# Value products placed four steps behind their round, and stand-in products in the last 46 steps

### What is the reference?

```python
x = x + attention(layernorm(x))   # causal softmax over 2048 keys, 16 heads of 16
x = x + ffn(layernorm(x))         # 256 -> 1024, butterfly, gelu, butterfly, 1024 -> 256
x = x + mixer(layernorm(x))       # decayed running sum, gate, two 256 x 256 products
x = x + ffn(layernorm(x))         # the same weights again

def attention(x):
    q, k, v = x @ W_q, x @ W_k, x @ W_v           # split into heads
    s = where(causal, -inf, q @ k.T)
    return (softmax(s / sqrt(16)) @ v) @ W_o + b_o
```

### What does the change do?

In the plan every round's value products now come four steps behind the round's last tile. Before, full rounds came two steps behind (three for a group's first), rounds on the diagonal three (four for the first group's), wedges and corners three. The group's copy of `p_out` stays four steps behind the corner, which is now the corner's own step. In the last unit's steps that have no peak, TensorE issues two products of 512 columns into banks that nobody reads, in the places of the peak's.

```diff
     LEAD = 46
+    LATE = 4
...
                 last = len(self.tiles) - 1
-                late = 2 + (kind == "diag") + (kb == 0)
-                self.add("pv", last + late, (g, kind, kb, last - 1, rounds, masked))
+                self.add("pv", last + self.LATE, (g, kind, kb, last - 1, rounds, masked))
...
-            self.add("pv", last + 3, (g, "wedge", 4 * g + 1, last - 1, rounds, masked))
+            self.add("pv", last + self.LATE, (g, "wedge", 4 * g + 1, last - 1, rounds, masked))
...
-            self.add("pv", c + 3, (g, "corner", 4 * g + 2, c, rounds, masked))
+            self.add("pv", c + self.LATE, (g, "corner", 4 * g + 2, c, rounds, masked))
             rounds += 1
-            self.add("o_copy", c + 4, (g, rounds))
+            self.add("o_copy", c + self.LATE, (g, rounds))
...
+            def keep_warm(par):
+                pe.matmul(p_m[:, par], q_op[1][half(par, PROD), 0, 0:P], k_op[1][half(par, PROD), 0, 0:BLK],
+                          start=True, stop=True, skip_group_check=True)
+
             def step(u, z, s, before, after):
                 peaks = [(v, (z + rel) % 2, j) for v, rel, j in ST.peak_due(s, u, after)]
+                alone = u == UNITS - 1 and not peaks and s < N
+                if alone and s == N - ST.LEAD:
+                    wait(pe, peak_taken, N * UNITS)
                 for v, y, j in peaks:
                     peak_mask(v, y, j)
                 if 0 <= s < N:
                     score_bank(u, z, s, 0)
                 for v, y, j in peaks:
                     peak_bank(v, y, j, 1)
+                if alone:
+                    keep_warm(1)
                 if 0 <= s < N:
                     score_bank(u, z, s, 1)
                 for v, y, j in peaks:
                     peak_bank(v, y, j, 0).then_inc(peak_ready, 1)
+                if alone:
+                    keep_warm(0)
                 for v, rel, *what in ST.due("pv", s, u, before, after):
                     values_product(v, (z + rel) % 2, *what)
```

### Where does the old version spend its time?

The page is one execution under the profiler, slowest core; times in us unless marked ns, Lnnn a source line. Parts: engine busy times, 40 slices in busy tenths (PEclk is TensorE's granted clock), DMA queues, the critical chain, the costliest instruction groups (busy, mean ns, idle before and its releaser), DMA issues. The chain is left out here.

```text
span 2787.8 us, 49412 instructions
## 1 busy us (share of the span) xinstructions
PE 2552.5 (92%) x18392; PEld 1586.9 (57%) x18392; DVE 2098.7 (75%) x3086; ACT 1712.9 (61%) x3167; POOL 560.8 (20%) x1208
## 2 busy tenths in 40 slices
PE   3798899999999999999999999859999999999999
PEld 2675333333333333333433333259999988888888
DVE  6667899889988898898889888045455477677774
ACT  4342477777777777777777777734444454445543
POOL 0111111211121112121211121142333311211111
PEclk7897799999999999999999999979999999999999
DMA  6594320332023113312320220421111000000000
GB/s 152 186 297 160 55 49 20 61 61 48 21 59 63 39 30 59 63 21 48 59 59 20 53 59 14 126 102 41 36 46 39 24 1 16 16 24 16 16 16 24
DMA packets 116444, 160.39 MB, mean 58 GB/s; under 512 B 42155, under 2 KB 75694, under 8 KB 110062
## 3 DMA queue, kind: packets, MB, share of 16 engines
q1 hardware_dynamic: 102750, 152.73, 21.6%
q10 hardware_dynamic: 13456, 4.50, 0.8%
HBM read 94.14 MB, written 61.34 MB: 56 GB/s over the span
## 5 line engine op out<-in xcount | busy, mean ns | idle before, releaser
L1046 ACT ACTIVATE prob<-p_score 128x512 f32<-128x512 f32 x2176 | 1141.8, 602 | 399.3 <-PE p_score L1070 396.6
L998 DVE TENSOR_REDUCE part_max<-p_peak 128x2 f32<-128x1024 f32 x896 | 1063.0, 1217 | 117.3 <-PE p_peak L1103 112.5
L1070 PE MATMUL p_score<-q_op,k_op 50*128 50x512 f32 (+3 forms) x2560 | 853.4, 419 | 67.8 <-DVE part_max L998 27.2
L1103 PE MATMUL p_peak<-k_op,q_op 48*128 48x512 f32 (+3 forms) x2560 | 861.9, 436 | 13.1 <-DVE part_max L998 10.4
L1070 PEld LDWEIGHTS p_score<-q_op,k_op 50*128 50x128 f32 x2560 | 402.7, 187 | 578.8 <-DVE part_max L998 313.1
L1126 PE MATMUL p_out<-prob,v_op 128*32 128x512 f32 (+3 forms) x5120 | 595.8, 547 | 22.9 <-ACT o_t L1052 22.9
L1103 PEld LDWEIGHTS p_peak<-k_op,q_op 48*128 48x128 f32 x2560 | 398.1, 191 | 28.7 <-DVE part_max L998 24.1
L1624 PE MATMUL d_y<-down_half,d_hidden 128*128 128x256 f32 x3072 | 381.7, 284 | 2.6 <-DVE d_hidden L1400 2.6
L1612 PE MATMUL d_h<-d_x_t,up_half 128*128 128x512 f32 x1536 | 371.4, 399 | 11.6 <-DVE d_x_t L1395 5.9
L1624 PEld LDWEIGHTS d_y<-down_half,d_hidden 128*128 128x128 f32 x3072 | 370.7, 189 | 4.0 <-DVE d_hidden L1400 3.1
L1612 PEld LDWEIGHTS d_h<-d_x_t,up_half 128*128 128x128 f32 x1536 | 286.5, 189 | 85.1 <-ACT d_gelu L1519 12.3
(11 more groups left out here) (123 smaller groups left out, 2141.9 us busy)
## 6 DMA issues: line engine op xcount, KB each, us to landing
q_op<-q_parts SPq DMA_DIRECT2D x96, 256.0 KB, 6.4
k_op<-k_parts SPq DMA_DIRECT2D x96, 256.0 KB, 6.4
q_parts<-a_parts SPq DMA_DIRECT2D x32, 512.0 KB, 4.1
k_parts<-a_parts SPq DMA_DIRECT2D x32, 512.0 KB, 5.9
ctx<-o_t SPq DMA_DIRECT2D x64, 256.0 KB, 3.9
x_early<-in_L_attn_a_x SPq DMA_DIRECT2D x16, 512.0 KB, 6.5
num<-ctx SPq DMA_DIRECT2D x64, 128.0 KB
inv_rows<-inv SPq DMA_DIRECT2D x64, 128.0 KB
```

The source lines that it names most:

```text
L998: dve.tensor_reduce(part_max[:, g, 2 * p:2 * p + 2, at], tile, AX.X, ALU.max)\
L1046: act.activation(prob[:, i % ST.PBUF, par, :], p_s[:, ST.place(z, s, par)], ACT.Exp, scale=SCALE)\
L1070: return pe.matmul(out[:, at:at + n], k_op[z][half(par, ROWS), p, kb * P:(kb + 1) * P], q_op[z][half(par, ROWS), p, q0:q0 + n], start=True ...
L1103: return pe.matmul(bank[:, at:at + n], q_op[y][half(par, PROD), p, q0:q0 + P], k_op[y][half(par, PROD), p, key:key + n], start=start, stop ...
```

### What were the times without the change?

| what | value |
| --- | --- |
| time, median of 3 runs | 2797.7 us (2782.36 to 2798.76) |
| profiled execution, its time | 2789.61 us |
| profiled execution, its span | 2787.8 us |
| TensorE busy, share of the span | 92% |
| VectorE busy | 75% |
| ScalarE busy | 61% |
| VectorE maxima of 1024 elements (line 998) | 896 of 1217 ns |

### What was expected?

TensorE was taken to set the attention's pace, busy 93.5 of 100 us, with VectorE close at 90.1. From 2797.7 us, 30 for group-end waits and 2.5 for stand-ins came off: 2765 us, between 2744 and 2785.

### Did it help?

The kernel now needs 1.6% less time.

The changed kernel took 2745.64 us (median of 4 runs, 2743.79 to 2748.51) against 2795.38 us for the kernel before on the same chip: a ratio of 0.9837 with a 95% interval of 0.9807 to 0.9866. The medians lie 49.7 us apart. The profiled execution took 2748.51 us with a span of 2746.8 us, 41.0 us under the span of the profiled execution before, which was shorter than that kernel's median.

What follows compares the result with a forecast made beforehand.

Steps and rivals of the forecast that it cites:

- The wait for the copy: At group ends, TensorE's 0.48 us wait for ScalarE's copy of old sums, ahead of the first value products, should go.
- The way in which the time was to end on the other side: ScalarE stands still at the copy, handing TensorE 0.5 us per group: 32 us, or 2830 us; slower by over 1%: 0.07.
- What VectorE would take back: Waits for maxima in the attention: VectorE, almost as busy, takes back some of at most 45 us, leaving 30 us.
- The 0.22 us for an exponential: At group ends, TensorE's wait with two rounds' products close together; even distances of two steps should remove it, 64 groups.
- The stand-ins: In the last 46 steps they fill gaps, change no pace, and may keep away the half-clock stretch: about 2.5 us.

### Why was the prediction right, and where its terms were off?

The main cause. The time fell by 1.6% because TensorE, which sets the pace of the attention, lost waits at the ends of groups: the main stage, from the first exponential to the last masked maximum, went from 1443.0 to 1403.2 us. Two things did it, and they overlap: ScalarE's copy of `p_out` is done before the new group's first value products want the bank, and the even distances shorten the waits for VectorE's maxima. With the stand-in products in every kernel, so that the last steps are alike, the four orders took (old and even stand for the places of the value products before and after the change; the copy is that of `p_out`):

| | copy a step later (TensorE waits) | copy in the corner's step |
| --- | --- | --- |
| old, uneven places of the value products | 2787.9 us | 2758.4 us |
| even places | 2765.5 us | 2745.6 us |

The copy's place is worth 29.5 us on the old order and 19.9 us on the even one; even places are worth 22.3 us with the wait and 12.7 us without; both together 42.2 us. The kernels of the table did not all run on the same chip; the kernel before ran beside each, with medians from 2792.4 to 2795.4 us, so differences of some 3 us in it say nothing.

The forecast and luck. The prediction named two waits of TensorE at the end of each group, 0.48 us for the copy and 0.22 us for an exponential, counted 64 x 0.70 = 45 us at most and took 30 us of it, with 2.5 us more for the stand-ins: 2765 us. The measured 2745.64 us lie only 1.6 us above the lower end of its range. The wait for the copy was the right mechanism. But it stood in 48 groups and not in 64, 22.9 us in all, as TensorE's waits before say (us in total, times, longest):

```profile
PE p_out L1126 <- ACT o_t L1052: 22.9, 48, 0.5
```

The other wait stayed, and where the prediction let VectorE take something back, the waits for it fell by about as much as the copy's wait. That these errors left the time inside the range is in part luck.

The wait for the copy. The prediction said that TensorE's 0.48 us ahead of a group's first value products would go because these come one step later. They did: idle time ahead of value products fell from 22.9 us to nothing. When the copy alone was put a step later in the changed kernel, the wait came back, 28.3 us in 59 waits between 300 and 1700 us, and the kernel took 19.9 us more. The way in which the time was to end on the other side, that ScalarE stands still at the copy for the corner's products, did not happen. Ahead of its 64 copies (line 1052) it stood idle for 1.8 us in all, twice:

```profile
its engine sat idle before it (us, times) until:
  PE p_out L1126: 1.8, 2
```

What VectorE would take back. This is the term that was mis-sized. I counted 30 of at most 45 us, since VectorE, busy 90 of 100 us, would turn part of the gain into waits for maxima; the main stage gained 39.8 us. The waits for maxima did not grow, they fell: on the page from 27.2 to 16.7 us ahead of scores and from 14.9 to 2.9 us ahead of the masks' products. An engine that is busy 90% on the mean can still be waited for in bursts. Under the old order the value products of two rounds lay three steps apart at two places: ahead of the diagonal round's products in most groups, and behind the corner's where a unit ends. There TensorE ran ahead and met a maximum that was not done. The timeline of the whole main stage before has 0.78 us in 15 groups and about 0.4 us in some 30 at the first place, and 0.42 us in 15 at the second, some 30 us in all; the changed kernel has no two rounds so far apart. At other places of a group's end products lay only one step apart, and VectorE idled for a peak: 112.5 us in all ahead of its 1024-element maxima (line 998) before, 76.4 us after. With even places its busy share rose to 92 of 100 us and TensorE's waits for it fell. Only the placing does this: with the stand-ins and the earlier copy but the old places, TensorE still had 24.4 and 11.6 us of these waits between 300 and 1700 us. The depth does not matter: the changed kernel with the value products three steps behind, in place of four, took 2747.4 us. How the placing shortens the waits is read from the timelines; that it does is shown by these runs.

The 0.22 us for an exponential. I put it down to two rounds' products that stood close together and let it go in 64 groups. It stayed: the changed kernel's timeline still has it, with 0.20 us, and between 400 and 1600 us of the span TensorE waited for an exponential 47 times against 52, 9.8 us against 10.9. This part of the 0.70 us per group was wrong; the fall of the waits for maxima, 22.5 us on the page, stood in its place.

The stand-ins. The prediction held that these products, which nobody reads, change no pace and give 2.5 us by keeping the clock. In the two profiled executions the last stretch, from the last masked maximum to the last copy, did fall by 3.3 us, and put into the kernel before alone they moved its time by 0.2%, with an interval that reaches 1. But the term was read from one execution, in which the clock was at half for only about 7 us in one piece. Without them the changed kernel took 21.5 us more: the granted clock fell to 0.50 some 23 us behind the last maximum and stayed there for some 57 us, so that the last stretch took 83.1 in place of 63.3 us. The kernel before with its copy a step earlier, also without stand-ins, had 80.3 us there. So without stand-ins the stretch took 66.6, 80.3 and 83.1 us in the profiled executions of three kernels, and with them 63.3 to 66.6 us in those of five, of which the two longest had a short fall of the clock at the beginning. They are not a gain of a fixed size; they take away a loss that varies. The times bear this out: with the stand-ins alone, ten executions lay between 2786.6 and 2793.6 us, and thirteen of the kernel before beside them between 2783.2 and 2821.6 us.

The clock in the last stretch. In all three kernels without stand-ins the granted clock fell 21 to 23 us behind the start of the last masked maximum, and TensorE had been busy about 4.1 of 5 us until then. In the changed kernel without them no gap ahead of the fall was above 0.49 us. What differs is how long the fall lasted. The kernel before was back at 1.00 after some 7 us, ran 34 us at the same 4.1 of 5 us, and fell again for the last 3 us. With its copy a step earlier it was back after some 13 us and fell again some 7 us later, to the end of the stretch, as these stretches of 5 us show (busy time of TensorE, its weight loads, VectorE, ScalarE and GpSimd, each with its count, then the granted clock and two columns of DMA):

```profile
1740.00:1745.00 5.00, 4.74 (x30) 1.61 (x26) 0.00 (x0) 3.14 (x7) 0.00 (x0) 0.50 0.75 241
1745.00:1750.00 5.00, 4.82 (x21) 0.85 (x21) 0.00 (x0) 2.04 (x5) 0.00 (x0) 0.62 1.03 353
1750.00:1755.00 5.00, 4.28 (x24) 1.27 (x24) 0.25 (x1) 3.93 (x9) 0.00 (x0) 1.00 0.55 193
1755.00:1760.00 5.00, 4.29 (x14) 1.17 (x13) 0.00 (x0) 3.10 (x7) 0.00 (x0) 0.56 0.03 3
```

The changed kernel, with stand-ins, was busy 4.6 of 5 us and kept 1.00 throughout. The Trainium skill, in "TensorE: Matmul & The Clock Gate", section "A second HAM failure mode: psum-queue depth-cycling", tells of a kernel whose TensorE idles so briefly and so often between groups of matmuls that its clock changes back and forth between the two levels. The rows above agree in the going back and forth, with 1.00 for some 7 us between two falls; in the changed kernel without stand-ins the clock stayed low for some 57 us and did not come back while the stretch lasted.

A third part of the gain is the clock in the main stage. In the kernel before it fell five times between 400 and 1700 us, each time for some 3 us at a group's end and right behind one of the waits for a maximum named above (0.78 or 0.42 us). Here are two stretches of 4 us of the kernel before, with the same columns:

```profile
1058.00:1062.00 4.00, 3.50 (x28) 1.69 (x24) 3.71 (x4) 3.80 (x9) 2.87 (x6) 0.90 0.79 133
1062.00:1066.00 4.00, 4.00 (x31) 1.22 (x24) 2.22 (x2) 1.53 (x3) 0.23 (x1) 0.68 1.04 188
```

And this is TensorE's timeline there; the value products of the last line already take 1.93 us:

```profile
1060.48 0.50 PE L1070 MATMUL p_score<-q_op,k_op 50*128 50x512 f32 x1 [0.41 <-DVE part_max L998]
1061.03 0.69 PE L1070 MATMUL p_score<-q_op,k_op 50*128 50x512 f32 x1
1061.65 1.93 PE L1126 MATMUL p_out<-prob,v_op 128*32 128x512 f32 x8
```

4 x 0.10 and 4 x 0.32 make 1.7 us of full-clock time lost in this one; five alike are 8.5 us, an estimate from these rows. In the kernel before with stand-ins alone, seven of the thirteen stretches of 100 us from 400 to 1700 us lie below 1.00, one of them at 0.91, which fits with its profiled main stage being 10 us longer still. The other kernels, each of which lost at least one of the two kinds of waits, have 1.00 in all thirteen. That either cure removes the falls fits with the two gains not adding up (29.5 and 22.3 us alone, 42.2 us together, so 9.6 us are in both). That the falls come from the waits was not tried by itself, and one such wait is not enough: with the old places and the earlier copy the 0.78 us were still there in 15 groups, without a fall.

What stays open is why the clock, after falling at nearly the same place of the last stretch in all three kernels without stand-ins, came back soon in one, for a while in another and not at all in the third.

### What carries over to other kernels?

Where two engines are both over 90% busy, look for the places where work of one comes unevenly, not only for the greatest wait: a plan that puts every consumer at the same distance behind its producer took away waits for an engine that seemed to have no room left. Let a copy that frees an accumulator stand in the step of its last product, with two steps to the next use. And when a stage loses one of its users of TensorE, look at the granted clock of that stage in more than one execution before sizing what filler work is worth.

### What did the runs show of the hardware that was not expected?

At the lower clock (0.50) the same eight value products took 1.94 us in place of 1.06 us, and 512 columns of score 0.79 instead of 0.50 us, so a stretch that ScalarE seemed to share with TensorE became TensorE's alone: 4.07 us for a pair of steps instead of 2.6. The stand-ins, two unread products per step, 33.7 us of matmul time in 92 instructions, cost no time: the pair of steps took 2.6 us with them as without them at full clock. And the mean granted clock of a whole execution went with its time: of the thirteen executions of the kernel before, the slowest, 2821.58 us, had 0.951 and the fastest, 2783.21 us, 0.968.
